# Reordering one quarter of a fused scan and mixture-of-experts kernel: VectorE's six instructions, ScalarE's next decay and tanh, B's load

**Trace summary.** How to read it: one execution, slowest core, us unless ns; L and a number is a source line. 1 busy time by engine, 2 the same in 40 slices (tenths; PEclk the granted TensorE clock), 3 DMA queues, 4 the chain that set the end, 5 groups by cost and what they waited for, 6 DMA issues and landing times.

```text
span 1165.7 us, 10797 instructions
## 1 busy us (share of the span) xinstructions
PE 994.7 (85%) x2400; PEld 436.6 (37%) x2400; DVE 933.8 (80%) x1247; ACT 399.8 (34%) x645; POOL 639.2 (55%) x530
## 2 busy tenths in 40 slices
PE   6765677766998997977989987969999999999997
PEld 3422222332433433532433432623333345444443
DVE  4479999989999989789999989699999976333433
ACT  2353446242444652142444642143333322111111
POOL 0056978637867867257877867069888850000000
PEclk9777999888999998997999999989999999999999
DMA  4021112043554452332544542334565532434432
GB/s 150 1 66 54 59 59 70 6 122 113 136 139 136 131 161 71 119 95 98 150 126 127 161 135 90 96 108 141 153 167 149 166 112 69 137 120 135 126 122 68
DMA packets 84496, 129.44 MB, mean 111 GB/s; under 512 B 11740, under 2 KB 32860, under 8 KB 84324
## 3 DMA queue, kind: packets, MB, share of 16 engines
q1 hardware_dynamic: 84144, 128.41, 37.1%
q10 hardware_dynamic: 308, 0.54, 0.2%
HBM read 126.01 MB, written 2.90 MB: 111 GB/s over the span
## 4 chain that ended last, share of the span: by engine, by line
DVE 36%; PE 31%; issue 9%; ACT 2%; DVEq 1%; ACTq 0%
DVE states L896 11%; PE bank L1205 9%; PE bank L1194 8%; DVE d_bu L881 8%; PE bank L1183 7%; DVE bank L913 4%; DVE inter L923 3%; DVE act L904 3%; PE bank L1241 2%; ACT bank L588 1%; PE bank L1154 1%; DVE bank L832 1%; DVE dt L862 1%; PE bank L1178 1%; DVE z_gate L802 1%
## 5 line engine op out<-in xcount | busy, mean ns | idle before, releaser
L470 POOL TENSOR_TENSOR prod<-states,c_repl 128x512 f32<-128x512 f32 x256 | 354.0, 1388 | 215.6 <-DVE states L896 214.6
L896 DVE TENSOR_TENSOR_SCAN states<-bank,carry,d_bu 128x512 f32<-128x512 f32 x248 | 313.3, 1276 | 29.7 <-DVE d_bu L881 14.5
L588 ACT ACTIVATE bank<-dt,a_neg 128x512 f32<-128x512 f32 x256 | 176.2, 690 | 395.1 <-DVE states L896 394.9
L1194 PE MATMUL bank<-h_moe,w_gu 128*128 128x512 f32 x512 | 258.1, 628 | 57.9 <-DVE bank L913 57.7
L1183 PE MATMUL bank<-h_moe,w_gu 128*128 128x512 f32 x512 | 251.2, 614 | 9.8 <-issue 7.5
L479 POOL TENSOR_TENSOR y<-y,prod 128x512 f32<-128x512 f32 x192 | 245.7, 1280 | 17.5 <-ACT y L652 1.5
L1205 PE MATMUL bank<-inter,w_down 128*128 128x512 f32 (+1 forms) x528 | 248.3, 593 | 1.4 <-DVE inter L923 1.4
L1194 PEld LDWEIGHTS bank<-h_moe,w_gu 128*128 128x128 f32 x512 | 95.2, 195 | 203.5 <-DVE bank L913 105.2
L602 ACT ACTIVATE act<-bank 128x512 f32<-128x512 f32 x132 | 77.1, 584 | 229.6 <-PE bank L1183 206.8
L1183 PEld LDWEIGHTS bank<-h_moe,w_gu 128*128 128x128 f32 x512 | 97.6, 198 | 143.4 <-issue 126.6
L913 DVE TENSOR_TENSOR bank<-act,bank 128x512 f32<-128x512 f32 x132 | 91.8, 696 | 70.5 <-PE bank L1194 59.9
(11 more groups left out here) (129 smaller groups left out, 649.5 us busy)
## 6 DMA issues: line engine op xcount, KB each, us to landing
w_gu<-pair_w SPq DMA_DIRECT2D x132, 256.0 KB, 2.7
w_rep<-w_scratch SPq DMA_DIRECT2D x264, 128.0 KB, 3.0
w_down<-pair_w SPq DMA_DIRECT2D x132, 128.0 KB, 2.5
b_rep<-bc_scratch SPq DMA_DIRECT2D x64, 256.0 KB, 4.0
c_repl<-bc_scratch SPq DMA_DIRECT2D x64, 256.0 KB, 4.5
x_tok<-x_in SPq DMA_DIRECT2D x4, 512.0 KB, 3.5
out_dram<-x_mid SPq DMA_DIRECT2D x4, 512.0 KB, 3.1
w_in<-in_proj SPq DMA_DIRECT2D x1, 1024.0 KB, 6.7
```

Of the source, the lines that this page charges most:

```text
L470: nc.gpsimd.tensor_tensor(prod[:, r, e, :], states[:, hf, d, :], c_repl[:, hf, :], ALU.mult).then_inc(prod_done[hf], 1)
L588: nc.scalar.activation(da_bank(p, i, e)[:], dt[p % 2][:, d, :], ACT.Exp, scale=a_neg[:, d, bass.ds(i * HALVES + c // 2, 1)]).then_inc(da_r ...
L896: v.tensor_tensor_scan(states[:, hf, d, :], da_bank(p, i, e)[:], d_input[:, e, :], carry[:, d, bass.ds(i * HALVES + hf, 1)], ALU.mult, ALU ...
L1194: last = mm(up_ps[:], w_gu[:, s, k * 2 * P + P:(k + 1) * 2 * P], h_moe[:, k, :], start=(k == 0), stop=(k == KH - 1))
```

**Timings so far.**

- time, median of 3 runs: 1167.91 us (1165.88 to 1168.69)
- time of the profiled execution: 1167.74 us
- its span in the profile: 1165.7 us
- TensorE (PE) busy: 994.7 us, 85%
- VectorE (DVE) busy: 933.8 us, 80%
- GpSimd (POOL) busy: 639.2 us, 55%
- ScalarE (ACT) busy: 399.8 us, 34%
- share of the chain that ended last: DVE 36%, PE 31%, issue 9%

**Reference program.**

```python
# Mamba: for each token t, channels d, states n
dt = softplus(dt_r @ dt_w + dt_b);  A = -exp(A_log)
state = exp(dt_t[:, :, None] * A) * state + (dt_t * u_t)[:, :, None] * B_t[:, None, :]
y = einsum('bdn,bn->bd', state, C_t)
# ... y = (y + u*D) * silu(gate), out projection, residual, layer norm
# experts (W holds the weights of the 8 chosen experts, 0 elsewhere)
inter = silu(gate) * up                 # gate, up = x @ gu_w of each expert
out = einsum('nei,ehi->nh', inter * W[:, :, None], dp_w)   # + shared expert
```

**Patch.**

- VectorE, stages 1 to 3: the order of a quarter was d_bu, scan, gate, product, scan, weighting. It becomes scan, gate, weighting of the pair before, scan, d_bu of the next quarter, product.
- ScalarE, all stages that scan: the copy of B into PSUM, the first decay and the tanh of a quarter move ahead of the pieces that stand behind the quarter before.
- SyncE: the load of B for a half of a body is issued half a body sooner, and where B is copied to PSUM, it waits for that copy instead of for d_bu.
- The last body of a rolled loop is peeled, as the last quarter differs.

```diff
@@ at_quarters
-                with eng.Fori(first, BODIES) as i:
+                with eng.Fori(first, BODIES - 1) as i:
                     for c in range(SLOTS):
                         quarter(i, c)
+                for c in range(SLOTS):
+                    quarter(BODIES - 1, c)
@@ sync
             def load_b(p, i, hf):
-                wait_alone(sp, dbu_done[hf], (i + p * BODIES) * 2 + FREE)
+                before, body = (p - 1, BODIES - 1) if isinstance(i, int) and i == 0 else (p, i - 1)
+                if b_in_psum(before, body):
+                    wait_alone(sp, b_ps_ready, b_copies(before, body, hf))
+                else:
+                    wait_alone(sp, dbu_done[hf], (i + p * BODIES) * 2 + FREE)
...
                     sp.wait_ge(bc_written, 16 * (p + 1))
+                    load_b(p, 0, 0)
                 def quarter(i, c):
-                    if scan and c % 2 == 0:
-                        load_b(p, i, c // 2)
+                    if scan and c == 0:
+                        load_b(p, i, 1)
+                    elif scan and c == 2 and not (isinstance(i, int) and i == BODIES - 1):
+                        load_b(p, i + 1, 0)
@@ scalar
-                def quarter(i, c):
+                def head(i, c):
                     if scan and c % 2 == 0 and b_in_psum(p, i):
                         copy_b(p, i, c // 2)
                     if scan:
                         decay(p, i, c, 0)
                     if moe and not (isinstance(i, int) and i == 0):
                         pair_tanh(m, (i - 1) * SLOTS + c, c % 2)
+
+                def quarter(i, c):
+                    static = isinstance(i, int)
+                    if static and i == 0 and c == 0:
+                        head(i, c)
                     if scan:
                         decay(p, i, c, 1)
+                    if c < SLOTS - 1:
+                        head(i, c + 1)
+                    elif not (static and i == BODIES - 1):
+                        head(i + 1, 0)
@@ vector
-                    if scan:
+                    if not moe:
                         inputs(p, i, c)
-                        if not moe and (i > 0 or c > 0):
+                        if i > 0 or c > 0:
                             beside(i * SLOTS + c - 1)
                         unit(p, i, c, 0)
-                    if pair:
-                        pair_gate(m, j, c % 2)
-                        pair_up(m, j, c % 2)
-                    if scan:
                         unit(p, i, c, 1)
-                    if pair:
-                        pair_weigh(m, j, c, i)
+                    elif not scan:
+                        if pair:
+                            pair_gate(m, j, c % 2)
+                            pair_up(m, j, c % 2)
+                            pair_weigh(m, j, c, i)
+                    else:
+                        if isinstance(i, int) and i == 0 and c == 0:
+                            inputs(p, i, c)
+                        unit(p, i, c, 0)
+                        if pair:
+                            pair_gate(m, j, c % 2)
+                            if not (isinstance(i, int) and i == 1 and c == 0):
+                                pair_weigh(m, j - 1, (c + SLOTS - 1) % SLOTS, i if c > 0 else i - 1)
+                        unit(p, i, c, 1)
+                        if c < SLOTS - 1:
+                            inputs(p, i, c + 1)
+                        elif not (isinstance(i, int) and i == BODIES - 1):
+                            inputs(p, i + 1, 0)
+                        if pair:
+                            pair_up(m, j, c % 2)
...
                 at_quarters(dve, p, quarter, piece)
+                if scan and moe:
+                    pair_weigh(m, PAIRS - LATE - 1, SLOTS - 1, BODIES - 1)
```

**Effect.** The kernel now needs 1.7% more time.

The changed kernel takes 1185.84 us (median; 1184.87 to 1187.21), the kernel before 1167.78 us on the same chip: a ratio of 1.0166, 95% interval 1.0146 to 1.0185. It is slower. The profiled execution took 1184.87 us, its span is 1182.8 us.

A forecast was written before the change was run, and what follows sets the result against it. The prediction took VectorE to bound the kernel, TensorE and GpSimd close behind. It summed 1168 - 11 (last stage) - 14 (two stages before) + 13 (late ScalarE pieces) = 1156 us, 8 times in 10 between 1138 and 1171.

The forecast's parts named there:

- VectorE bounds a quarter: Three stages with scans beside expert pairs: VectorE sets the pace, TensorE and GpSimd close behind; a quarter takes VectorE 5.79 us.
- takes away 0.4 us, 0.5 at most: Each VectorE quarter: other work between dependent instructions saves at most 0.50 us, counted as 0.4 since TensorE and GpSimd limit it.
- 11 were predicted: Last scanning stage: 28 quarters, each shorter by the counted 0.4 us, give -11 us.
- ScalarE's pieces would come late for VectorE in the convolution: Convolution in two stages: the tap, behind the next decay and tanh, adds 1.6 us for each of eight blocks, +13 us.
- The 14 us of gain in these two stages: The two stages before the last: some 36 quarters that TensorE doesn't bound get shorter, -14 us.
- The prediction's case for a slower kernel: ScalarE's pieces for VectorE wait about 3 us behind the tanh in eight blocks, 24 us and more; 1174 us; slower 0.17.
- its second condition: Last scanning stage, in the case for a slower kernel: the shifted matmuls eat the gain there too.

**Why the prediction was wrong.**

The prediction had 1156 us, faster; the kernel takes 1185.84 us, 1.66% slower.

The main cause is one instruction: ScalarE's tanh of the next expert pair, set ahead of ScalarE's pieces of the next chunk. With that tanh alone put back behind the pieces the kernel took 1152.04 us, 33.8 us less, and was 1.2% faster than before. The tanh has to wait for a gate matmul, and two results of ScalarE that VectorE needs at the end of a quarter then wait with it: the convolution's tap (the term to which VectorE adds the others) and the convolution's own tanh.

The convolution fills eight quarters of each of the two stages that have experts and prepare a next chunk: four blocks of channels, each with a quarter for the tap and one for the tanh. Point by point:

- That VectorE bounds a quarter, and that putting other work between an instruction and the one that needs it takes away 0.4 us, 0.5 at most: right, and a little low. The quarter of the last scanning stage went from 5.79 to 5.27 us. That this stage took 11.5 us less, where 11 were predicted, is partly luck: its quarters gained 14.3 us, and the stretch from its last quarter to its end, where expert pairs without a scan are left over, took 3.2 us longer, which the prediction had not counted.
- That ScalarE's pieces would come late for VectorE in the convolution: right as a mechanism. This is the step that failed by its size. It put one new wait of 1.6 us on each of eight blocks, 13 us. The wait for the tap was 1.68 us in the last three blocks of the later stage, as sized, 1.98 to 2.58 us in those of the earlier, and 3.3 and 3.7 us in the first block of a stage. But each block has a second wait, for the convolution's tanh, of 1.5 to 2.2 us. The two came to 34 us over both stages, over 4 us a block. Against the kernel before, the eight quarters grew from 56.8 to 72.1 us in one stage and to 70.6 in the other, 29 us in all; with the gain counted for those 16 quarters (0.4 us each) the prediction had 7.
- What made much of the second wait was not in the sum at all. Through the stall of VectorE, and because the weighting now stands behind the next scan and gate, TensorE stood for 3.42 us, and the next gate matmuls ran at the lower clock, 3.40 us instead of 1.88. With that gap filled by matmuls of zeros the gate took 1.96 us, the second wait fell from 1.85 to 0.41 us, the convolution gave back 13.6 of its 29 us, and the kernel took 1171.05 us.
- The 14 us of gain in these two stages: too much. About 8 of them were for quarters outside the convolution, and there the stages gained 29.1 - 25.1 = 4 us in all. The nine quarters behind the convolution, where TensorE is full, stayed at 56.1 us. The quarter with the logarithm grew from 9.9 and 9.5 to 12.1 us, since its second decay now stands behind the tanh and the logarithm (VectorE waited 3.91 us for it; before, it had waited 1.13 us in that quarter, for the first decay). The stretch from the last quarter to the end of the stage grew by 1.6 and 2.5 us.
- The prediction's case for a slower kernel named the tanh as the cause and 24 us and more as its price, near the 29 us measured. Its total, 1174 us, was still 12 us short, and its second condition, that the last stage's gain would be lost too, did not come about.

ScalarE's order makes the loss whatever VectorE's order is: with ScalarE's part alone on the kernel before, the time was 1213.08 us; with VectorE's part, B's earlier load and no change to ScalarE it was 1151.36 us. ScalarE's part alone lacks VectorE's gain: in its profile the last scanning stage took 3.9 us more than before, where the whole change took 11.5 less. The rest of the difference was not taken apart.

The first scanning stage ended 2.6 us later with the whole change. It has no expert tanh, and of ScalarE's instructions only the first decay moved ahead there. Its eight convolution quarters took 40.0 us in every kernel with that decay moved, and 38.0 us in the kernel before and with ScalarE's part undone; so the decay alone has a price as well. A kernel in which only the copy of B moves ahead was not run.

**What to carry to other kernels.**

An instruction moved ahead on an engine that is idle two thirds of the time is not free: everything behind it in that engine's order inherits its wait. Move ahead what can run at once, and ask of each moved instruction what it waits for and who needs the work now behind it. Where a stall spreads, follow it to TensorE: a gap there can cost a second time, in the clock of the matmuls behind it.

**What the runs showed of the hardware.**

In the changed kernel, each of the eight groups of four gate matmuls that followed a 3.42 us wait in the convolution took 3.05 to 3.75 us. The granted clock in one of these stretches, and in the one behind it, in the windows of the changed kernel:

```profile
631.40:634.60 3.20, 3.18 (x4) 1.48 (x5) 2.79 (x3) 0.69 (x1) 3.05 (x5) 0.54 0.09 33
634.60:637.00 2.40, 2.40 (x7) 1.14 (x6) 0.96 (x2) 1.09 (x2) 0.89 (x1) 1.00 0.00 0
```

That is 0.54 of full speed, so nearly all of it at 1.2 GHz, while in the 2.40 us behind it the clock was 1.00 again. Waits of 1.57 us in the kernel with the tanh alone put back, and of 1.26 us in the kernel before, were followed by matmuls at full clock. With the weighting moved right behind the product, TensorE waited about 2.47 us in each of the eight blocks: behind five of these waits the clock was 0.56 to 0.70, behind three it was 1.00, so the length of a wait did not decide it alone. The Trainium skill, "TensorE: Matmul & The Clock Gate", section "Loop structure matters more than you think", gives a long wait for a DMA between matmuls as a case in which the clock falls; the trace agrees, with a wait for VectorE in the DMA's place.

In the last scanning stage of the kernel before, an instruction of VectorE that waits for the one right ahead of it began 0.11 us (product behind gate) or 0.04 to 0.33 us, mostly 0.23 (scan behind d_bu), after that one's end; what sets the 0.04 apart from the 0.23 stays open. With another instruction in between it began about 0.09 us before the end of its neighbour. With the same six instructions that made 5.79 us a quarter into 5.27. The Trainium skill, "VectorE: DVE Perf Modes", section "The DRAIN you can't avoid", reports a chain of copies that took the same time with a semaphore behind each copy as with one at the end. No run here repeats that chain; here what an instruction waits for cost time when it was its direct neighbour.
